# Another table of steps for a cross-attention kernel on eight cores

**Trace summary.** How to read it: one execution, slowest core, us unless ns; L and a number is a source line. 1 busy time by engine, 2 the same in 40 slices (tenths; PEclk the granted TensorE clock), 3 DMA queues, 4 the chain that set the end, 5 groups by cost and what they waited for, 6 DMA issues and landing times.

```text
span 243.8 us, 5052 instructions; the slowest of 8 cores (235.6 to 243.8 us)
## 1 busy us (share of the span) xinstructions
PE 201.1 (83%) x1887; PEld 155.1 (64%) x1887; DVE 147.7 (61%) x277; ACT 126.4 (52%) x287; POOL 106.9 (44%) x142
## 2 busy tenths in 40 slices
PE   0096999966928979879779989999999989999984
PEld 0085959956817738557477567778776756757553
DVE  3255134227804665556836898798697957777842
ACT  2346463206302694687835776767664864631220
POOL 0007571225700562726714727855743451535252
PEclk9999599997985897999958999999999999999999
DMA  6999538699995284654886723855826133234222
GB/s 124 268 309 303 157 97 227 144 383 240 265 265 132 73 217 131 180 133 103 209 183 160 197 70 85 228 150 170 206 72 187 54 114 104 90 113 132 76 85 109
DMA packets 33584, 39.91 MB, mean 164 GB/s; under 512 B 4124, under 2 KB 28404, under 8 KB 33560
## 3 DMA queue, kind: packets, MB, share of 16 engines
q1 hardware_dynamic: 32175, 36.95, 55.7%
q10 hardware_dynamic: 1385, 2.64, 3.1%
HBM read 17.89 MB, written 5.08 MB: 94 GB/s over the span
## 4 chain that ended last, share of the span: by engine, by line
PE 51%; DMA 17%; DVE 15%; ACT 6%; issue 4%; SPq 4%; ACTq 1%; POOL 0%; DVEq 0%
DMA q_stack<-q_part 8%; PE a_ps L618 7%; PE t_ps L665 6%; PE t_ps L678 6%; PE r_ps L657 5%; PE q_ps L595 5%; PE b_ps L645 5%; DVE m_sb L993 4%; DMA v_rows<-v_pad 4%; DVE p_sb L1007 4%; DMA txt_land<-in_ctx_txt 4%; SPq L501 4%; PE q_ps L599 3%; PE a_ps L725 2%; PE q_ps L693 2%
## 5 line engine op out<-in xcount | busy, mean ns | idle before, releaser
L993 DVE TENSOR_REDUCE m_sb<-a_ps 128x8 f32<-128x616 f32 x80 | 46.1, 618 | 32.8 <-PE a_ps L618 32.5
L1007 DVE TENSOR_TENSOR p_sb<-r_ps,p_sb 120x512 f32<-120x512 f32 x80 | 51.6, 683 | 13.5 <-PE r_ps L657 12.9
L841 ACT ACTIVATE p_sb<-b_ps 120x512 f32<-120x512 f32 x80 | 45.2, 600 | 10.8 <-PE b_ps L645 10.5
L618 PE MATMUL a_ps<-k_stack,q_stack 96*128 96x120 bf16 x320 | 26.9, 235 | 14.2 <-DMA q_stack<-q_part 8.1
L1088 POOL TENSOR_TENSOR q_rest<-q_rest,q_part 128x256 f32<-128x256 f32 x24 | 16.1, 672 | 42.8 <-ACT q_rest L817 42.8
L618 PEld LDWEIGHTS a_ps<-k_stack,q_stack 96*128 96x128 bf16 x320 | 20.9, 107 | 18.9 <-DMA q_stack<-q_part 9.2
L645 PE MATMUL b_ps<-q_stack,k_stack 108*120 108x256 bf16 x160 | 29.0, 285 | 4.3 <-ACT p_sb L841 3.2
L1143 POOL TENSOR_TENSOR att_lo<-t_raw,att_hi 128x256 fp32r<-128x256 f32 x24 | 17.5, 731 | 33.3 <-ACT t_raw L888 33.1
L657 PE MATMUL r_ps<-inv_stack,bcast_sb 96*120 96x256 bf16 x160 | 30.0, 284 | 1.9 <-DVE p_sb L1007 1.9
L645 PEld LDWEIGHTS b_ps<-q_stack,k_stack 108*120 108x120 bf16 x160 | 17.1, 134 | 13.0 <-ACT p_sb L841 7.3
L595 PE MATMUL q_ps<-x_hi,wq_hi 128*128 128x256 f32 x66 | 22.2, 358 | 3.0 <-DVE wq_lo L1037 2.0
(11 more groups left out here) (133 smaller groups left out, 387.9 us busy)
## 6 DMA issues: line engine op xcount, KB each, us to landing
q_stack<-q_part SPq DMA_DIRECT2D x48, 192.0 KB, 3.5
k_stack<-k_blk SPq DMA_DIRECT2D x46, 90.0 KB, 3.2
x_sb<-in_x_t SPq DMA_DIRECT2D x8, 384.0 KB, 6.6
xres<-in_x SPq DMA_DIRECT2D x8, 320.0 KB, 3.3
out<-xres SPq DMA_DIRECT2D x8, 320.0 KB, 2.4
v_rows<-v_pad ACTq DMA_DIRECT2D x6, 320.0 KB, 8.7
v_sb<-v_rows SPq DMA_DIRECT2D x8, 192.5 KB
inv_stack<-inv_part SPq DMA_DIRECT2D x24, 64.0 KB, 2.3
```

The source lines that it names most:

```text
L618: last = nc.tensor.matmul(a_ps[:, bank, j * NKEY:(j + 1) * NKEY], q_stack[0:NROW, i, at, half * P:(half + 1) * P], k_stack[0:NROW, i, at, ...
L841: nc.scalar.activation(p_sb[:, b % PB, 2 * u:2 * u + 2, :], score_bank(PAIRS * b + u), ACT.Exp, scale=SCALE).then_inc(exp_done, 1)
L993: nc.vector.tensor_reduce(dst(first, first + 1), src[:, :, :, at:at + n], AX.X, ALU.max)
L1007: nc.vector.tensor_tensor(both, norm_bank(PAIRS * b + u), both, ALU.mult).then_inc(p_done, 1)
```

**Timings so far.**

| | before |
|---|---|
| time, median of 2 runs | 244.59 us (243.94 to 245.24) |
| profiled execution | 245.71 us |
| its span, slowest core (core 3) | 243.8 us |
| spans of the 8 cores | 235.6 to 243.8 us |
| granted TensorE clock, core 3 | 0.937 |
| TensorE busy | 201.1 us, 83% |
| VectorE / ScalarE / GpSimd busy | 147.7 / 126.4 / 106.9 us |
| chain that ended last, by engine | PE 51%, DMA 17%, DVE 15%, ACT 6% |

**Task.**

```python
q = _heads(hidden_states @ to_q_w)                       # x: 64 x 256 x 320, 20 heads of 16
h_txt = _sdpa(q, _heads(ehs_txt @ to_k_w), _heads(ehs_txt @ to_v_w))           # 77 keys
h_obj = _sdpa(q, _heads(ehs_obj @ to_k_object_w), _heads(ehs_obj @ to_v_object_w))  # 4
h_oth = _sdpa(q, _heads(ehs_oth @ to_k_others_w), _heads(ehs_oth @ to_v_others_w))  # 4
h_ip = _sdpa(q, _heads(ehs_ip @ to_k_ip_w), _heads(ehs_ip @ to_v_ip_w))        # 35
out = _merge(h_txt) + _merge(h_obj) + _merge(h_oth) + _merge(h_ip)
out = out @ to_out_w + to_out_b
out = (out + residual) / RESCALE                         # RESCALE = 1.0
```

**Modification.** All step numbers but the constants of the code around them are replaced: the eight starting steps of each stage, the offsets within a stage, and the single lists of the key and value tiles. No instruction, wait, buffer or operand differs; only the order in which each engine's stream is emitted does. Entry 0 of `QUERIES`, `KEYS` and `INPUTS` and entries 0 to 2 of `LOADS` aren't used.

```diff
--- before.py
+++ after.py
@@ -88,16 +88,16 @@
-LOADS = (-407, -313, -169, 265, 295, 420, 826, 881)
-INPUTS = (-247, -210, 246, 429, 594, 758, 952, 1174)
-QUERIES = (158, 203, 381, 549, 730, 920, 1088, 1295)
-KEYS = (34, 107, 248, 486, 691, 864, 1089, 1274)
-MAXIMUMS = (164, 324, 511, 691, 878, 1033, 1241, 1430)
-SOFTMAX = (413, 586, 767, 955, 1145, 1322, 1506, 1718)
-SUMS = (614, 776, 972, 1147, 1339, 1522, 1720, 1902)
-WEIGHTS = (820, 1006, 1184, 1376, 1572, 1765, 1971, 2144)
-OUTPUTS = (1182, 1377, 1554, 1747, 1942, 2126, 2346, 2657)
-RESIDUALS = (586, 1183, 1439, 1568, 1668, 1950, 2202, 2244)
+LOADS = (45, 117, 292, 319, 495, 616, 778, 975)
+INPUTS = (-86, 7, 295, 490, 671, 851, 998, 1217)
+QUERIES = (-37, 206, 392, 568, 757, 932, 1118, 1296)
+KEYS = (-75, 177, 252, 530, 693, 921, 1038, 1265)
+MAXIMUMS = (174, 378, 546, 732, 919, 1099, 1270, 1442)
+SOFTMAX = (423, 630, 807, 986, 1155, 1330, 1515, 1699)
+SUMS = (683, 848, 1010, 1197, 1362, 1537, 1709, 1908)
+WEIGHTS = (876, 1051, 1222, 1399, 1583, 1769, 1926, 2105)
+OUTPUTS = (1225, 1400, 1575, 1763, 1882, 2053, 2298, 2822)
+RESIDUALS = (1049, 1185, 1419, 1560, 1628, 1798, 2221, 2293)
 def at(origin, *steps):
@@ -107,55 +107,55 @@
 X_LOAD = at(LOADS, 0)
 X_AT = at(INPUTS, 0)
-X_LOW = at(INPUTS, 6)
-Q_AT = at(QUERIES, 0, 13, 28)
-Q_HIGH = at(QUERIES, -20, 5, 22)
-Q_LEFT = at(QUERIES, -31, -16, 7)
-Q_MID = at(QUERIES, 5, 19, 39)
-Q_LOW = at(QUERIES, -14, 17, 27)
-Q_LOAD = at(QUERIES, 8, 19, 33)
-K_LOAD = at(KEYS, 0, 19)
-MAX_AT = at(MAXIMUMS, 0, 47, 61, 81, 98)
-MAXIMA = at(MAXIMUMS, 2, 24, 47, 74, 86)
-MAX_HIGH = at(MAXIMUMS, 106)
-MAX_LEFT = at(MAXIMUMS, 92)
-MAX_MID = at(MAXIMUMS, 148)
-MAX_LOW = at(MAXIMUMS, 118)
-MT_AT = at(MAXIMUMS, 175)
-MT_COPY = at(MAXIMUMS, 181)
-M_LOAD = at(MAXIMUMS, 159)
-SCORES = at(SOFTMAX, 0, 0, 21, 24, 40, 47, 72, 80, 129, 132)
-EXPS = at(SOFTMAX, -8, -4, 18, 25, 51, 63, 75, 81, 110, 131)
+X_LOW = at(INPUTS, 25)
+Q_AT = at(QUERIES, 0, 20, 58)
+Q_HIGH = at(QUERIES, 18, 49, 63)
+Q_LEFT = at(QUERIES, -2, 39, 64)
+Q_MID = at(QUERIES, 51, 57, 84)
+Q_LOW = at(QUERIES, 56, 58, 80)
+Q_LOAD = at(QUERIES, 6, 12, 14)
+K_LOAD = at(KEYS, 0, 28)
+MAX_AT = at(MAXIMUMS, 0, 30, 49, 85, 100)
+MAXIMA = at(MAXIMUMS, 7, 54, 73, 98, 125)
+MAX_HIGH = at(MAXIMUMS, 126)
+MAX_LEFT = at(MAXIMUMS, 117)
+MAX_MID = at(MAXIMUMS, 144)
+MAX_LOW = at(MAXIMUMS, 126)
+MT_AT = at(MAXIMUMS, 160)
+MT_COPY = at(MAXIMUMS, 180)
+M_LOAD = at(MAXIMUMS, 97)
+SCORES = at(SOFTMAX, 0, 6, 37, 46, 64, 71, 91, 109, 136, 137)
+EXPS = at(SOFTMAX, 19, 39, 50, 64, 86, 99, 109, 128, 174, 175)
 DENS = at(SUMS, 0)
-DEN_COPY = at(SUMS, 0)
-INVERT = at(SUMS, 19)
-INV_HIGH = at(SUMS, 65)
-INV_LEFT = at(SUMS, 68)
-INV_MID = at(SUMS, 100)
-INV_LOW = at(SUMS, 90)
-INV_STACK = at(SUMS, 56, 112, 115)
-NORMS = at(WEIGHTS, 0, 4, 36, 48, 88, 107, 118, 124, 153, 161)
-NORMALISE = at(WEIGHTS, 15, 16, 35, 41, 61, 88, 106, 111, 142, 158)
-V_LOAD = at(WEIGHTS, -18)
-ATTENDS = at(WEIGHTS, 109, 176, 215)
-T_COPY = at(WEIGHTS, 99, 179, 247)
-T_LOW = at(WEIGHTS, 92, 175, 217)
-BIAS_AT = at(OUTPUTS, -72)
-O_AT = at(OUTPUTS, 0, 91)
-FINISH = at(OUTPUTS, 7, 72)
-OUT_STORE = at(OUTPUTS, 77)
+DEN_COPY = at(SUMS, 12)
+INVERT = at(SUMS, 34)
+INV_HIGH = at(SUMS, 74)
+INV_LEFT = at(SUMS, 53)
+INV_MID = at(SUMS, 92)
+INV_LOW = at(SUMS, 69)
+INV_STACK = at(SUMS, -11, 33, 35)
+NORMS = at(WEIGHTS, 0, 8, 28, 43, 58, 74, 91, 116, 132, 141)
+NORMALISE = at(WEIGHTS, 18, 32, 34, 51, 92, 111, 119, 130, 132, 165)
+V_LOAD = at(WEIGHTS, -84)
+ATTENDS = at(WEIGHTS, 83, 157, 195)
+T_COPY = at(WEIGHTS, 114, 176, 255)
+T_LOW = at(WEIGHTS, 132, 196, 232)
+BIAS_AT = at(OUTPUTS, -37)
+O_AT = at(OUTPUTS, 0, 55)
+FINISH = at(OUTPUTS, 16, 81)
+OUT_STORE = at(OUTPUTS, 31)
 RES_LOAD = at(RESIDUALS, 0)
-SPLIT_AT = (207, 436)
-K_AT = (-611, -332, -224)
-KEY_HIGH = (-983, -436, -150)
-KEY_REST = (-979, -432, -146)
-KEY_MID = (-610, 18, 149)
-KEY_LOW = (-606, 22, 153)
-V_AT = (-567, -393, -310, -147, -23, 251, 269, 315, 438)
-V_PAD = (-904, -607, -595, -275, -147, 288, 291, 403, 506)
-V_STORE = (-931, -489, -391, -155, -27, 314, 391, 440, 510)
-BEGIN, END = -1003, 2788
+SPLIT_AT = (262, 501)
+K_AT = (-291, -55, 199)
+KEY_HIGH = (-614, -328, 299)
+KEY_REST = (-610, -324, 303)
+KEY_MID = (-405, -58, 409)
+KEY_LOW = (-401, -54, 413)
+V_AT = (-240, -227, -189, -43, 47, 296, 309, 319, 502)
+V_PAD = (-1155, -1119, -765, -221, -35, 337, 389, 465, 542)
+V_STORE = (-563, -533, -488, 71, 247, 303, 439, 504, 581)
+BEGIN, END = -1175, 2943
 CHUNKS = ((0, 8), (8, 16), (16, HEADS))
```

**After the run.** Faster: a run takes 1.3% less time than it did.

The kernel takes 243.14 us (median of 11 runs, 240.83 to 245.17); runs of the kernel before beside it took 245.86 us (median of 10). The ratio is 0.9869, with a 95% interval of 0.9817 to 0.9921: 1.3% less time, clear of noise. Each trace shows a single execution. The traces are compared by the mean of the 8 cores, which one late core moves little.

The account below looks back on a forecast made before the run. TensorE was taken to set the pace from about 100 us on, with only the stalls before it to win. The sum -0.5 + 1.5 - 3.0 = -2 us, zero behind, gave 242.8 us, range 238 to 249.

Parts of the forecast that it names:

- Step 1: TensorE's stall at 56.54 us: moving the last key tile there frees nothing at once; VectorE's subtraction leaves the path, -0.5 us.
- Step 2: TensorE's wait at 72.86 us for batch 1's queries: projection ends one score tile later, wait grows about 1.5 us.
- Step 3: From the 72.86 us wait to 100 us: about 1.5 us back at batch 2's query stack, another 1.5 from gaps.
- Step 4: Stages behind 100 us: zero change, uncertainty 4 us, as the query projection's lead over the maxima stays alike.
- The rival at 249 us: Score-bank copies late on ScalarE: 0.3 us stalls once or twice per batch, adding 4 to 5 us; no separate chance.

**Why the prediction was right, and where its steps were not.**

**The outcome.** Forecast were 242.8 us, about 2 us less; measured were 243.14 us beside 245.86, a ratio of 0.9869, about 3.2 us less. The direction and the place (all of it ahead of 100 us) were right. That the two absolute times agree within 0.4 us is in part luck: the median of the kernel before was, over more runs, 1.3 us higher than the one the sum started from. The terms of the sum were -0.5 and +1.5 us up to batch 1's first maxima tile, -3.0 behind it up to 100 us, and 0 for the rest; measured, as the mean of the cores, were -0.9 up to that tile, -2.7 from it to batch 2's first maxima tile, and +0.4 from there to the end.

**The main cause.** The gain is made where batch 1's maxima hand over to batch 2: the first maxima tile of batch 2 starts at 83.4 us and not at 87.0 (mean of the cores), and from there to the end both kernels need 153 us. With the new order up to that tile and the old one behind it the kernel has all of the gain (ratio 0.986); the other way round the trace's mean span is 0.6 us below before, all of it present ahead of the first difference (the ratio there is 0.9911, with an interval of 0.9847 to 0.9975, so a small gain of the later stages is not excluded). That tile has two conditions that were met 0.4 us apart in the old order, the landing of its queries (86.9 us) and the end of the split of batch 1's maxima with their transposition (86.5 us); the new order brings both about 3.6 us forward (83.3 and 82.8 us). The moves work only together. Batch 2 projected earlier alone gave 1.0022 of the time: its queries landed only 0.5 us earlier, since the projection waits 1.0 us for the bank that still holds batch 0's transposed maxima, and the maxima of batch 1 behind it ended 1.3 us later. The transposition of batch 0's maxima moved ahead of batch 1's first maxima tile alone gave 1.0034, both together 0.9957 (interval 0.9917 to 0.9996) and a mean span 1.9 us lower. With both the queries land at 84.4 us, and the split, which ends at 85.2 us, holds the tile. The place of the first scores of batch 0 counts too: put back behind batch 1's fourth maxima tile in the new order, they delay ScalarE's first copy for that split by 1.6 us, the tile by 2.0 us and the end by 3.6 us. The last piece is the split itself, 4.9 us from the last reduction to its last part in the old order and 2.7 us in the new. GpSimd no longer spends 2.8 us on batch 3's input between the two subtractions, and ScalarE no longer has the output weights (1.0 us) and a third exponential between its two copies. This is read from the traces; neither was moved by itself in a run, so their shares are argued and not shown.

**Step 1, "the store still ends the stall, the move frees nothing at once": wrong, and without effect.** It took the first store to be issued at the same moment in both orders. In the old order VectorE's subtraction for a key tile stands ahead of its copy of the first values, so the store is issued at 40.75 us, behind two of the three loads of value weights (640 KB each, their issues ending at 39.7, 40.3 and 40.9 us), and lands at 49.4 us; in the new one it is issued at 39.2, ahead of two of the three, and lands at 44.7. Batch 0's maxima end 1.8 us earlier, where 0.5 us were forecast; kernels that differ only behind this moment have it at 60.0 to 62.3 us, so only the store's landing (47.8 to 49.4 us with the old order of the key tiles, 44.7 to 45.2 with the new) is clear of that scatter. With the key tiles' steps alone changed the store landed at 45.0 us, but the kernel took 0.9995 of the time: the queries of batch 1 landed at 69.8 us in place of 69.3, though issued 2.4 us earlier. The Trainium skill, "DMA: Bandwidth & Descriptors", section "Issuing engines are not separate DMA queues", says that loads of all issuing engines run on the same 16 DMA engines and interleave; the trace agrees: ScalarE's store took 8.6 us when issued behind SyncE's weight loads and 5.5 us when issued ahead of two of the three.

**Step 2, "the wait for batch 1's queries grows by 1.5 us": wrong in sign.** The projection does end one score tile later, and the queries are issued later, but by 0.7 us, and they land 0.9 us earlier (68.4 for 69.3). Half a microsecond of that is there at 28 us, ahead of all that the table orders. For the rest the order on SyncE was left out of the sum: the input of batch 3 is issued at 71.8 us and not at 64.7, that of batch 4 at 86.7 and not at 67.3, so they no longer share the DMA engines with these queries. This was not moved by itself: in the three kernels that have the new order of the inputs these queries landed at 68.4 to 68.9 us, in the eight others at 68.9 to 69.8.

**Step 3, "3.0 us are given back up to 100 us": right in size, half in mechanism.** From the first maxima tile of batch 1 to that of batch 2 it takes 15.0 us and not 17.6, 2.7 us less. The sum named the earlier projection and the earlier transposition of batch 0's maxima, and both are needed. It did not see the second condition of the tile, nor that early scores need the load of batch 0's maxima early: placed early without it they made the mean span 241.2 us where the two moves alone had 237.7.

**Step 4, "zero for the stages behind": right within 0.4 us.** From batch 2's first maxima tile to the end it takes 152.7 us before and 153.1 after.

**The rival at 249 us**, score banks freed late by ScalarE, did not come: on the slowest core TensorE waits 2.7 us for exponentials after and 3.2 us before. It also misread the diff: exponentials stand 13 to 38 steps behind their scores, not 19 to 44, and since a step orders one engine's stream alone, such a distance between two engines is no time. Its price was summed too high as well: 0.3 us once or twice in each of 8 batches make 2.4 to 4.8 us, not 4 to 5.

**What to carry to other kernels.**

Where several chains end at one instruction within a microsecond, moving one of them gains no more than its distance to the next: here queries that landed 2.5 us earlier moved the tile by 1.2 us. Look for all the conditions of that instruction, and test the moves together before calling any of them worthless. In a kernel whose engines each run one fixed stream, ask of every early move which load, bank or copy it needs, and whether that one was moved too, on SyncE's stream as well. To place the gain of a new order, splice the old and the new one at a moment that both share, and compare the time from that moment to the end.

**What was not expected of the hardware.**

- Issuing a transfer 2.4 us earlier among heavy traffic did not make it land earlier (59.1 to 69.8 us against 61.5 to 69.3), while in the same kernel a store issued 1.0 us earlier, ahead of two of three loads of 640 KB and not behind two, landed 4.4 us earlier. In the eleven kernels the last of these queries are issued at 59.1 to 62.8 us and land at 68.4 to 69.8 us, the ones issued first not ahead of the ones issued last.
- Between 70 and 90 us the granted clock of TensorE, mean of the cores, was 0.80 before and 0.92 with the new table, and 0.92 again with its front half alone; the old order with two moves had 0.85. But the old front half with the new rest, the same order as before up to batch 2's first maxima tile, had 0.85 too, so up to half of the difference can be scatter between executions. It moves between two levels (1.2 and 2.4 GHz). Between 50 and 70 us TensorE was busy for 12.6 us before and 14.3 after, but with the new front half alone for 13.2. Whether the higher clock is a result of the earlier work or took part in the gain stays open. From the start of batch 1's first maxima tile to its last reduction it is 11.7 us before and 11.1 us after, so in that stretch its part was 0.6 us at most.
